# Three order changes inside a fused attention stage: keys' low part first on GpSimd, the block turn right behind the division, queries scaled ahead of the fourth maximum

## The diff under test

Three orders within engine queues change, nothing else. On GpSimd, `low_k` of the next group is issued ahead of `out_low` of this group's first sequence. On VectorE, `turn_back` follows `divide` at once, where before it stood between the maxima 0 and 1 of the next sequence. On VectorE, `scaled_query` stands at the head of the second half, ahead of the fourth maximum, where before it followed the fourth maximum and `turn_values`.

```diff
             def half(G, b, parity):
...
-                if b == 1 and inside(G):
-                    out_low(G * PAIR, 0)
                 if b == 0 and inside(G) and at(G)[0].vo_bias:
                     add_bias(G)
                 if rope and b == 1 and inside(G + 1):
                     low_k(G + 1, 1 - parity)
+                if b == 1 and inside(G):
+                    out_low(G * PAIR, 0)
...
-            def maxima(G, b, B, seq):
+            def maxima(G, b):
 
                 if inside(G):
-                    max_step(G, b, 0)
-                if not isinstance(B, int) or 0 <= B < N * PAIR:
-                    turn_back(B, seq)
-                if inside(G):
-                    max_step(G, b, 1)
-                    max_step(G, b, 2)
+                    for j in range(NQ - 1):
+                        max_step(G, b, j)
...
                 if inside(G - 1):
                     divide((G - 1) * PAIR + 1)
+                    turn_back((G - 1) * PAIR + 1, 1)
...
-                maxima(G, 1, (G - 1) * PAIR + 1, 1)
+                maxima(G, 1)
...
             def second_half(G, parity):
                 odd = 1 - parity
+                if inside(G + 2) and at(G + 2)[0].scaled_q and not at_first(G, -1):
+                    scaled_query(G + 2)
                 if inside(G):
                     max_step(G, 1, NQ - 1)
                     turn_values(G * PAIR)
...
-                if inside(G + 2) and at(G + 2)[0].scaled_q:
+                if inside(G + 2) and at(G + 2)[0].scaled_q and at_first(G, -1):
                     scaled_query(G + 2)
...
                 if inside(G):
                     divide(G * PAIR)
+                    turn_back(G * PAIR, 0)
...
-                    maxima(G + 1, 0, G * PAIR, 0)
+                    maxima(G + 1, 0)
```

More of the change, by code:

```diff
@@ L1296, in second_half @@
                 if at_first(G, -1):
-                    maxima(0, 0, -PAIR, 0)
-                if inside(G + 2) and at(G + 2)[0].scaled_q:
+                    maxima(0, 0)
+                if inside(G + 2) and at(G + 2)[0].scaled_q and at_first(G, -1):
                     scaled_query(G + 2)
```

## The program it belongs to

```python
x += L0_attn(layernorm(x))            # self-attention, RoPE, biases
x += L0_xattn(layernorm(x), ctx)      # entangled cross attention
x += L0_ffn(layernorm(x))             # top-1 of 8 LoRA experts
x += L1_attn(layernorm(x))            # plain self-attention
x += L1_xattn(layernorm(x), ctx, mask)# masked cross attention, biases
x += L1_ffn(layernorm(x))             # ternary weights
# attention:
scores = norm * einsum(q, k); probs = softmax(scores); out = einsum(probs, v) @ Wout
```

## Where the time went without the edit

| | |
|---|---|
| time, median of 3 | 1342.42 us |
| the profiled execution's own time | 1336.35 us |
| its span | 1334.5 us |
| busy: TensorE (PE) / VectorE (DVE) / ScalarE (ACT) / GpSimd (POOL) | 1222.3 / 1009.3 / 802.9 / 393.2 us |
| 160 to 200 us (L0_attn): PE / DVE busy, granted clock | 34.66 / 29.23 of 40.00 us, 0.89 |
| 760 to 800 us (L1_attn): PE / DVE busy, granted clock | 39.10 / 38.59 of 40.00 us, 1.00 |
| 1000 to 1100 us (L1_xattn): PE / DVE busy, granted clock | 93.29 / 87.88 of 100.00 us, 1.00 |
| one group of L0_attn: `add_output` (L1202) begins at | 153.10 and 170.30 us |
| 40 to 280 us: PE's waits ahead of L1364 put down to ACT L904 | 24.1 us in 13, longest 1.9 |
| 40 to 280 us: PE's waits ahead of L1364 put down to POOL L827 | 4.1 us in 2, longest 2.2 |

### Profiler output for the unedited kernel

One profiled execution on the slowest core, in us unless ns is written; L12 is line 12 of the kernel. 1 busy time (PEld: TensorE's weight loads), 2 busy tenths in 40 slices (PEclk: granted clock), 3 DMA queues, 4 the chain that ended last, 5 costly groups with the idle time before them and its releaser, 6 DMA issues. The chain is left out here.

```text
span 1334.5 us, 41233 instructions
## 1 busy us (share of the span) xinstructions
PE 1222.3 (92%) x15386; PEld 1066.1 (80%) x15386; DVE 1009.3 (76%) x2524; ACT 802.9 (60%) x1659; POOL 393.2 (29%) x546
## 2 busy tenths in 40 slices
PE   8888888889998999999988999989999998799997
PEld 7777766668997999999976888877777766589997
DVE  7877777755666555556399999988888889768886
ACT  4666666645565645545367777666666676455563
POOL 2333322223222211212012111112222222288884
PEclk9988888889998999999999999999999999999999
DMA  7000000003110000000101000000000000000000
GB/s 243 2 2 0 0 0 1 2 1 126 38 34 12 22 1 0 0 1 1 51 11 66 1 0 0 3 10 27 18 18 16 16 17 2 18 9 32 24 33 33
DMA packets 17189, 29.69 MB, mean 22 GB/s; under 512 B 3792, under 2 KB 8016, under 8 KB 16688
## 3 DMA queue, kind: packets, MB, share of 16 engines
q1 hardware_dynamic: 17072, 28.10, 6.5%
HBM read 23.90 MB, written 4.19 MB: 21 GB/s over the span
## 5 line engine op out<-in xcount | busy, mean ns | idle before, releaser
L1116 DVE TENSOR_REDUCE a_row_max<-a_S 128x4 bf16<-128x512 f32 x384 | 245.0, 673 | 58.4 <-PE a_S L1355 33.9
L832 POOL TENSOR_TENSOR all_odd_split<-a_o_cols,all_odd_split 128x256 fp32r<-128x256 f32 x96 | 70.7, 736 | 579.7 <-ACT all_odd_split L884 579.7
L873 ACT ACTIVATE a_probs<-a_S 128x512 f32<-128x512 f32 x384 | 198.1, 607 | 34.1 <-PE a_S L1430 34.0
L1364 PE MATMUL a_S<-a_qm_hi,all_odd_split 32*128 32x256 f32 x1536 | 98.6, 311 | 46.9 <-ACT a_qm_hi L904 24.1
L1364 PEld LDWEIGHTS a_S<-a_qm_hi,all_odd_split 32*128 32x128 f32 x1536 | 72.9, 191 | 68.7 <-issue 31.6
L1443 PE MATMUL a_AV<-a_probs,a_v_pad 128*32 128x128 f32 x3072 | 105.4, 278 | 0.3 <-issue 0.2
L187 POOL TENSOR_TENSOR all_var_eps<-all_moments,all_ln_eps 128x2 f32<-128x2 f32 x96 | 26.1, 272 | 259.9 <-DVE all_moments L182 259.9
L884 ACT ACTIVATE all_odd_split<-a_o_cols 128x256 fp32r<-128x256 f32 x96 | 40.2, 419 | 98.4 <-DVE a_o_cols L1139 98.1
L106 PE MATMUL c_OUT<-all_odd_split,c_h_hi 128*128 128x256 f32 x512 | 95.0, 284 | 0.9 <-DVE all_x_res L2085 0.9
L879 ACT ACTIVATE a_max_rows<-a_S 128x128 bf16<-128x128 f32 x96 | 26.6, 277 | 108.4 <-PE a_S L1421 108.4
L1443 PEld LDWEIGHTS a_AV<-a_probs,a_v_pad 128*32 128x32 f32 x3072 | 78.7, 110 | 14.7 <-issue 1.3
(11 more groups left out here) (308 smaller groups left out, 3777.8 us busy)
## 6 DMA issues: line engine op xcount, KB each, us to landing
all_cx<-in_ctx_turned SPq DMA_DIRECT2D x32, 256.0 KB, 2.7
out_x<-all_x_res SPq DMA_DIRECT2D x16, 256.0 KB, 2.0
all_x_res<-in_x SPq DMA_DIRECT2D x7, 512.0 KB, 8.1
b_routed_wi<-in_L_ffn_wi_W SPq DMA_DIRECT2D x1, 1024.0 KB, 5.1
b_routed_wo<-in_L_ffn_wo_W SPq DMA_DIRECT2D x1, 1024.0 KB, 6.8
all_even_weights<-in_L_ffn_W_fc SPq DMA_DIRECT2D x1, 1024.0 KB, 4.8
all_even_weights<-in_L_ffn_W_proj SPq DMA_DIRECT2D x1, 1024.0 KB, 6.8
a_a_raw<-in_L_attn_Wqkv SPq DMA_DIRECT2D x3, 256.0 KB, 3.1
```

Of the source, the lines that this page charges most:

```text
L832: pool.tensor_tensor(o_lo[:, b], o_cols[b][:], f32(o_hi[:, b]), ALU.subtract).then_inc(olo_ok, 1)
L873: act.activation(probs[:, b * NQ + j, :], S2[j][:], ACT.Exp, scale=DH ** -0.5).then_inc(exp_ok, 1)
L1116: dve.tensor_reduce(row_max[:, j, 0:QH], S1[j][:].rearrange("p (h k) -> p h k", h=QH), AXX, ALU.max).then_inc(max_ok, 1)
L1364: pe.matmul(S2[j][:, c * HV * P:(c + 1) * HV * P], k[par][strip, c, tok], q[par][strip, c, b].rearrange("p h t -> p (h t)"), start=(c == 0 ...
```

## Measured

Faster: a run takes 4.8% less time than it did.

The changed kernel took 1278.79 us (median of 4 runs, 1273.02 to 1280.37), against 1343.03 us for the kernel before (median of 4, 1340.46 to 1344.86): a ratio of 0.9515, 95% interval 0.948 to 0.955, or 64 us less. The range on record, 1280 to 1322 us, was missed by 1.2 us, on the fast side. The two profiled executions differ by less, 1334.5 and 1278.2 us of span (56.3 us): that of the kernel before took 1336.35 us, less than any of its four timed runs.

What follows compares the result with a forecast made beforehand. Bounds: waits between engines in the first layer, full VectorE in L1_attn, VectorE-TensorE hand-overs in L1_xattn. Sum: 1342 - 31 (about 2.1 us over some 15 first-layer groups) - 10 (L1_xattn) - 0 (L1_attn) = 1301 us, range 1280 to 1322.

Steps and rivals of the forecast that it cites:

- What TensorE waited for: First layer, ahead of the scores: low keys issued first on GpSimd let the scores start 1.6 us sooner a group.
- Queries scaled ahead of the fourth maximum on VectorE: First layer, second half: TensorE's 0.80 us wait goes, the fourth maximum turns 0.3 us later; about 0.5 us gain a group.
- The clock term: TensorE's granted clock: shorter idle time may lift it from 0.89; given no size, taken to cancel against new VectorE waits.
- new waits on VectorE: Waits the new order adds on VectorE, said to take some gain back; given no size, taken to cancel the clock's lift.
- L1_xattn, the masked cross attention, 10 us forecast: Hand-overs between VectorE and TensorE: next maxima end up to 0.43 us sooner; 0.6 us a group over 16 groups, 10 us.
- L1_attn, none forecast: L1_attn, VectorE full at 38.59 of 40 us: only its queue's order changes, so 0 us gain.
- The feared slower outcome: Unhidden turn waits, delayed fourth maximum, no gain from early low keys: 1379 us, some 1350 if half hidden; slower: 0.03.

## Afterwards

### Why the prediction was right in direction and too small

Forecast were 1301 us, 41 us less than before; 64 us less were measured (1343.03 to 1278.79 us). The main cause of the outcome is that in L0_attn, the first attention layer, TensorE's wait for the keys' low part, which GpSimd makes, fell from 1.89 to 0.32 us a group, and the matmuls behind it no longer run at half clock. A group takes 13.60 us and not 17.20: 1.57 us of this is the wait, 1.28 us the clock, and 0.75 us a second wait, for the scaled queries. 48.0 of the 56.3 us between the two profiled executions lie in this layer.

- **What TensorE waited for: right.** The profile named a masked query on ScalarE as the releaser; the prediction read from the code and from GpSimd's rows that it was the keys' low part, behind the output's low part in GpSimd's queue, and put the gain at 1.6 us a group. With GpSimd's order alone, the keys' low part first, a group took 14.35 us; with the clock alone restored it takes 15.92 us, so the wait is worth 1.57 us.
- **Queries scaled ahead of the fourth maximum on VectorE: right, sized low.** TensorE waited 0.80 us for them, and 0.3 us were taken off since the fourth maximum moves back, which left 0.5 us a group. With the scaling put back behind that maximum, a group took 14.35 us and not 13.60: 0.75 us.
- **"Shorter idle time may also lift the granted clock [...]; I let these two cancel": wrong, and this is the step that failed.** The clock term was named, set against new waits on VectorE, and both left out. With TensorE kept busy by six unused matmuls, and the scores starting no sooner, the kernel took 1325.2 us and not 1341.67 (ratio 0.9866), and a group 15.92 us: the slow clock cost 1.28 us a group, 16.5 us in all. The trace of before had the size of it already. After 1.9 us of idle time the granted clock was 0.50 (1.2 GHz) for 2 us and below 1.00 for some 3 in all, and of two groups that follow each other, with 1.88 and 1.92 us of idle time, the one that kept the full clock took 15.79 us and the other 17.28; with the six unused matmuls the same two took 15.77 and 15.95. The new waits that should have cancelled it hardly came, though VectorE was busy for 149.32 of 160 us: in that stretch TensorE's waits ahead of the scores are at most 0.4 us, but for two of 1.1 us in the layer's last groups. With the clock's term in, 1.6 + 0.5 + 1.28 = 3.4 us a group; measured were 3.60. The forecast would have been 1301 - 16.5 = 1284.5 us.
- **L1_xattn, the masked cross attention, 10 us forecast, and L1_attn, none forecast: their sum came out near, by luck.** L1_attn and L1_xattn together took 12.1 us less in the profiled executions. But a steady group of L1_xattn took 0.4 us less (15.82 to 15.42) and not the forecast 0.6, and its sixteen groups 6.6 us less; L1_attn's sixteen took 5.5 us less, with a steady group at 13.25 us and not 13.50. The early turn, `turn_back` right behind `divide`, did most of it: alone it took the two layers from 463.9 to 456.6 us and gave steady groups of 15.3 to 15.4 us and 13.2 to 13.4. GpSimd's order alone left both at 15.82 and 13.50. L1_attn had been put at nothing because VectorE was full, busy for 38.59 of 40 us; it still idled 2.5 us in six waits ahead of a first maximum in 80 us, the turn filled these, and VectorE was then busy for 39.48 of 40 us.
- **The feared slower outcome did not come.** The turn right behind the division needs that division's result, and was given 0.1 us in each of 96 places. The trace has about that (a division ends at 157.69 + 0.39 = 158.08, its turn starts at 158.20), but it did not show in the time: with the turn alone the kernel took 1307.7 us. The forecast's figure for half of this outcome is also added up wrong: half of 37 us on top of 1342 is 1360 us, not 1350.

My own first account of the result had an error of the same kind. I held that the clock would fall as long as TensorE idled over 1 us. With the two VectorE orders alone it idled 1.3 us a group, the clock stayed at 0.99, and the kernel took 1293.55 us where I had expected 1315. So GpSimd's order or the two VectorE orders win the clock's 1.28 us whole, each without the other, and each shortens the same wait besides. A group of L0_attn loses 2.85 us by the one and 2.75 by the other, but 3.60 by both and not 5.60: of the 2.0 us that are in both, 1.28 are the clock's and some 0.7 the wait itself. That is why the parts bring 37 and 50 us alone, but 64 together and not 87.

The stretch of the two layers in between, and the rest with the last layer, took 1.9 us longer each in the profiled execution, though no order was changed in these layers. The granted clock goes with it. In the layers in between TensorE ran at half clock for 13.4 us before and 17.9 us after, with a fall at 626 to 631 us that the kernel before doesn't have; in the last part for 1.8 and 4.4 us. The six other kernels have the same code there: those with 13.6 or 13.7 us at half clock took 399.7 and 399.8 us for the layers in between, those with 16.8 to 18.1 us took 400.2 to 401.3 us. Why the falls move is not shown.

### What to carry to other kernels

When TensorE idles at the same place in each round, read the granted clock of the stretch behind the wait as well: the price of the wait is its length and what the slow matmuls add, here 1.57 and 1.28 us, and shortening the wait a little may win all of the second part. If one round of the trace kept the full clock, as the one of 15.79 us here, its length gives that price before anything is run. Two changes that shorten the same wait win that part only once, so test each alone before adding their gains. And where the trace names a releaser that the code doesn't wait for, look for the semaphore that the code does wait for: here an operation on an engine busy 29% of the time, which stood second in its queue.

### What was not expected of the hardware

A small difference in idle time decided whether TensorE ran on at half the clock. In the kernel before, twelve waits of 1.88 to 1.93 us ahead of the scores were each followed by 1.2 GHz; with the early turn alone the same wait was 1.21 to 1.27 us, and the clock held through the steady groups. So input data for the scores that came 0.65 us sooner were worth almost two microseconds a group (17.20 to 15.25 us). But the length of one wait does not decide it: before, one of 1.88 us at 56.16 us was followed by no fall, and with both VectorE orders alone, one of 1.24 us in the layer's last groups was (a row of the timeline, then two stretches with TensorE's busy time and the granted clock):

```profile
228.27 0.39 PE L1364 MATMUL a_S<-a_qm_hi,all_odd_split 32*128 32x256 f32 x4 [1.24 <-POOL all_odd_split L827]
```

```profile
228.20:229.90 1.70, 1.26 (x34) 1.00 0.00 0
229.90:232.90 3.00, 3.00 (x28) 0.50 0.00 0
```

What does decide it is not shown by these runs. Adding twelve matmul instructions a group made the kernel faster by 16.5 us, and adding 26 left it at 1342.3 us, since what they won in clock they lost in delay.
